# First context block loaded and split in four pieces, its key and value blocks ahead of the turn of the first layer norm

### What is the reference?

```python
def _L0_xattn_ref(latents, context, Wq, Wk, Wv, Wo):
    hidden_states = jnp.concatenate([context, latents], axis=1)
    q = (latents @ Wq).reshape(b, q_len, N_KV_HEADS, N_GROUPS, HEAD_DIM)
    k = (hidden_states @ Wk).reshape(b, kv_len, N_KV_HEADS, HEAD_DIM)
    v = (hidden_states @ Wv).reshape(b, kv_len, N_KV_HEADS, HEAD_DIM)
    scores = jnp.einsum('bqhgd,bkhd->bhgqk', q, k) * scale
    attn = jax.nn.softmax(scores.astype(jnp.float32), axis=-1).astype(q.dtype)
    out = jnp.einsum('bhgqk,bkhd->bqhgd', attn, v)
    return out.reshape(b, q_len, N_HEADS * HEAD_DIM) @ Wo
...
x = x + _L0_xattn_ref(_layernorm(x, axis=-1), ctx_4096, L0_xattn_Wq, L0_xattn_Wk, L0_xattn_Wv, L0_xattn_Wo)
...  # five more sublayers, each on the layer norm of x
```

### What does the change do?

The first context block is loaded by four transfers, one a slab, and copied and subtracted slab by slab; the first key step waits for a slab at a time. The transfer of the constants (among them the identity for the transposes) moves from second place to behind the value weights, and the second context block one place forward. In the plan of the first attention, the first layer norm becomes steps: VectorE's part (NORM) behind the weights, TensorE's transposes (XTURN) behind the first key and value steps, into another PSUM bank, ScalarE's copy (XOUT) behind the second block's. The second value step comes before the first queries instead of after, the split of the latent rows (LATENT) after them, and the third and fourth blocks are split at other places of the plan. The second attention keeps its order; its steps are renamed. The hunks left out rename a bank and share semaphores.

```diff
--- before.py
+++ after.py
@@ -122,17 +122,18 @@
         return plan
 
     if layer == 0:
-        plan = [("WK",), ("CTX", 0), ("WV",), ("CTX", 1)]
-        plan += both(keys(0)) + first_queries()[:4] + both(values(0, -1)) + first_queries()[4:] + both(values(1, -1))
+        plan = [("WK",), ("CTX", 0), ("WV",), ("K", 0), ("NORM",), ("KOUT", 0), ("CTX", 1), ("V", 0), ("XTURN",),
+                ("XOUT",), ("VOUT", 0, -1), ("V", 1), ("TURNED",)]
+        plan += first_queries()[:3] + [("VOUT", 1, -1), ("LATENT",), ("CTX", 2)] + first_queries()[3:]
         between = {}
         for c in range(4):
-            between[4 * c - 1] = ([("CTX", c + 2)] if c < 2 else []) + both(keys(c + 1))
+            between[4 * c - 1] = both(keys(c + 1)) + ([("CTX", 3)] if c == 0 else [])
             between[4 * c] = both(values(2 * c + 2, -1))
             if c < 3:
                 between[4 * c + 1] = both(values(2 * c + 3, -1))
         plan += between[-1] + opening(between)
     else:
-        plan = [("WK",), ("WV",)] + both(keys(0)) + [("NORM",)] + both(values(0, -1)) + [("TURNED",)]
+        plan = [("WK",), ("WV",)] + both(keys(0)) + [("XTURN",), ("XOUT",)] + both(values(0, -1)) + [("TURNED",)]
         plan += first_queries() + both(keys(1))
         fills = [values(1, -1), keys(2), values(2, -1), keys(3)] + [values(k, -1) for k in range(3, value_steps)]
         between = {k: both(fill) for k, fill in zip((0, 1, 3, 4, 6, 8, 10, 12, 14), fills)}
@@ -194,7 +195,10 @@
 
 SIGNALS = {
     "CTX": {},
+    "LATENT": {},
     "NORM": {},
+    "XTURN": {},
+    "XOUT": {},
     "TURNED": {},
     "COL": {},
     "WK": {"wk_hi": 1, "wk_lo": 1},
@@ -237,10 +241,13 @@
     "pe_steps": [("m_latent", 1), ("m_aT_full", 1), ("e_means", 1), ("e_logits", 1), ("e_chosen", 1),
                  ("s_dt_full", 1), ("s_cb_full", 2), ("f_logits", 1), ("f_rT_full", 1), ("f_scales", 2),
                  ("f_xT_full", 1), ("f_out_full", 1)],
-    "act_steps": [("m_sq", 2), ("m_aT_ready", 1), ("e_abs", 1), ("e_exp", 1), ("s_dt_abs", 1),
+    "act_steps": [("latent_hi", 1), ("m_sq", 2), ("m_aT_ready", 1), ("e_abs", 1), ("e_exp", 1), ("s_dt_abs", 1),
                   ("s_dt_exp", 1), ("s_a_exp", 1), ("s_dt_ln", 1),
                   ("f_sign_ready", 1), ("f_exp", 1), ("f_rT_ready", 1), ("f_os_ready", 1), ("f_xT_ready", 1)],
-    "dve_steps": [("m_var", 1), ("m_a_ready", 1), ("m_x_sum", 1),
+    "early_loads0": [("ctx_part1", 16), ("e_w2_in0", 16)],
+    "early_loads1": [("ctx_part2", 16), ("e_w2_in1", 16)],
+    "early_loads2": [("ctx_part3", 16), ("e_w2_in2", 16)],
+    "dve_steps": [("latent_lo", 1), ("m_var", 1), ("m_a_ready", 1), ("m_x_sum", 1),
                   ("e_weighed", 1), ("e_ratio", 1), ("e_neg_max", 1), ("e_choice", 1), ("e_x_sum", 1),
                   ("bq_scaled", 1), ("bo_added", 1), ("s_dt_u", 1), ("s_cb_ready", 2),
                   ("f_neg_max", 1), ("f_inv", 1), ("f_routing", 1),
...
@@ -463,12 +470,12 @@
 
         def ln_act(act, n):
             act.wait_ge(*reach("xln_turned", n + 1))
-            nc.scalar.activation(xlnT[:], banks[:, PV_BANK, :], ACT.Copy).then_inc(sem("xlnT_ready"), 1)
+            nc.scalar.activation(xlnT[:], banks[:, NORM_BANK if n else MAX_BANK, :], ACT.Copy).then_inc(sem("xlnT_ready"), 1)
 
         def ln_pe_turn(pe, n):
             pe.wait_ge(*reach("xln_ready", n + 1))
             for c in range(DC):
-                mm = pe.transpose(banks[:, PV_BANK, c * P:(c + 1) * P], xln[:, c * P:(c + 1) * P], ident)
+                mm = pe.transpose(banks[:, NORM_BANK if n else MAX_BANK, c * P:(c + 1) * P], xln[:, c * P:(c + 1) * P], ident)
             mm.then_inc(sem("xln_turned"), 1)
 
         def ln_pe(pe, n):
@@ -485,27 +492,44 @@
 
 
         def ctx_load(sp, n):
-            sp.dma_start(scores[:, 4 * n:4 * n + 4, :], a["ctxT"][:, 512 * n:512 * (n + 1)]
-                         .rearrange("(c p) n -> p c n", p=P)).then_inc(sem(f"ctx_in{n}"), 16)
-
-        def ctx_act(act):
+            if n:
+                sp.dma_start(scores[:, 4 * n:4 * n + 4, :], a["ctxT"][:, 512 * n:512 * (n + 1)]
+                             .rearrange("(c p) n -> p c n", p=P)).then_inc(sem(f"ctx_in{n}"), 16)
+                return
+            for c in range(DC):
+                sp.dma_start(scores[:, c, :], a["ctxT"][c * P:(c + 1) * P, 0:512]
+                             ).then_inc(sem(f"ctx_part{c}" if c else "ctx_in0"), 16)
+
+        def latent_act(act):
             act.wait_ge(*reach("xlnT_ready", 1))
-            nc.scalar.activation(ctx_hi[:, :, CTX:KMAX], xlnT[:], ACT.Copy).then_inc(sem("ctx_hi"), 1)
+            nc.scalar.activation(ctx_hi[:, :, CTX:KMAX], xlnT[:], ACT.Copy).then_inc(sem("latent_hi"), 1)
+
+        def latent_dve(dve):
+            dve.wait_ge(*reach("latent_hi", 1))
+            nc.vector.tensor_tensor(ctx_lo[:, :, CTX:KMAX], xlnT[:], ctx_hi[:, :, CTX:KMAX].bitcast(F32),
+                                    ALU.subtract).then_inc(sem("latent_lo"), 1)
 
         def ctx_act_block(act, n):
-            act.wait_ge(sem(f"ctx_in{n}"), 16)
-            nc.scalar.activation(ctx_hi[:, :, 512 * n:512 * (n + 1)], scores[:, 4 * n:4 * n + 4, :], ACT.Copy).then_inc(sem("ctx_hi"), 1)
-
-        def ctx_dve(dve):
-            dve.wait_ge(*reach("ctx_hi", 1))
-            nc.vector.tensor_tensor(ctx_lo[:, :, CTX:KMAX], xlnT[:], ctx_hi[:, :, CTX:KMAX].bitcast(F32),
-                                    ALU.subtract).then_inc(sem("ctx_lo"), 1)
+            if n:
+                act.wait_ge(sem(f"ctx_in{n}"), 16)
+                nc.scalar.activation(ctx_hi[:, :, 512 * n:512 * (n + 1)], scores[:, 4 * n:4 * n + 4, :], ACT.Copy
+                                     ).then_inc(sem("ctx_hi"), 1)
+                return
+            for c in range(DC):
+                act.wait_ge(*reach(f"ctx_part{c}" if c else "ctx_in0", 16))
+                nc.scalar.activation(ctx_hi[:, c, 0:512], scores[:, c, :], ACT.Copy).then_inc(sem("ctx_hi"), 1)
 
         def ctx_dve_block(dve, n):
-            dve.wait_ge(*reach("ctx_hi", n + 2))
-            k = slice(512 * n, 512 * (n + 1))
-            nc.vector.tensor_tensor(ctx_lo[:, :, k], scores[:, 4 * n:4 * n + 4, :], ctx_hi[:, :, k].bitcast(F32),
-                                    ALU.subtract).then_inc(sem("ctx_lo"), 1)
+            if n:
+                dve.wait_ge(*reach("ctx_hi", DC + n))
+                k = slice(512 * n, 512 * (n + 1))
+                nc.vector.tensor_tensor(ctx_lo[:, :, k], scores[:, 4 * n:4 * n + 4, :], ctx_hi[:, :, k].bitcast(F32),
+                                        ALU.subtract).then_inc(sem("ctx_lo"), 1)
+                return
+            for c in range(DC):
+                dve.wait_ge(*reach("ctx_hi", c + 1))
+                nc.vector.tensor_tensor(ctx_lo[:, c, 0:512], scores[:, c, :], ctx_hi[:, c, 0:512].bitcast(F32),
+                                        ALU.subtract).then_inc(sem("ctx_lo"), 1)
 
 
         def per_head(ap, n, w):
...
@@ -583,7 +608,9 @@
                 def between(n):
 
                     if L == 0:
-                        for block in {1: (0,), 4: (1,), 7: (2, 3)}.get(n, ()):
+                        if n == 3:
+                            sp.dma_start(const[:], a["const"]).then_inc(sem("const_in"), 16)
+                        for block in {1: (0,), 3: (1,), 7: (2, 3)}.get(n, ()):
                             ctx_load(sp, block)
                     elif n == RING:
 
@@ -646,10 +673,12 @@
 
                 def visit(e, t):
                     kind = e[0]
-                    if kind == "NORM":
-                        ln_pe_turn(pe, 3)
+                    if kind == "XTURN":
+                        if self.layer == 0:
+                            pe.wait_ge(*reach("const_in", 16))
+                        ln_pe_turn(pe, self.norm)
                     elif kind == "TURNED":
-                        pe.wait_ge(*reach("xlnT_ready", 4))
+                        pe.wait_ge(*reach("xlnT_ready", self.norm + 1))
                     elif kind in ("QA", "QB", "QC"):
                         if kind == "QA":
                             self.q_bank = bank_for(self.work_bank(t), "q_col", t.at("q_col") + 1)
@@ -669,10 +698,16 @@
                             pe.wait_ge(self.sem("wk_lo"), t.at("wk_lo"))
                         o, w = self.key_part(c)
                         if self.layer == 0 and t.local("K") < 5:
-                            pe.wait_ge(*reach("ctx_lo", c + 2 if c < 4 else 1))
-                        three_passes(pe, dst[:, 0:w],
-                                     [(wk_hi[:, d, :], wk_lo[:, d, :], ctx_hi[:, d, o:o + w], ctx_lo[:, d, o:o + w])
-                                      for d in range(DC)]).then_inc(self.sem("k_full"), 1)
+                            if c < 4:
+                                pe.wait_ge(*reach("ctx_lo", DC + c if c else 1))
+                            else:
+                                pe.wait_ge(*reach("latent_lo", 1))
```

(39 more changed lines are left out.)

### What does the profiler show before the change?

The page is one execution under the profiler, slowest core; times in us unless marked ns, Lnnn a source line. Parts: engine busy times, 40 slices in busy tenths (PEclk is TensorE's granted clock), DMA queues, the critical chain, the costliest instruction groups (busy, mean ns, idle before and its releaser), DMA issues.

```text
span 1285.4 us, 17189 instructions
## 1 busy us (share of the span) xinstructions
PE 1218.6 (95%) x6016; PEld 887.7 (69%) x6016; DVE 716.0 (56%) x1325; ACT 616.3 (48%) x1248; POOL 447.2 (35%) x367
## 2 busy tenths in 40 slices
PE   5999999999999897999999999999999778999996
PEld 5966767866655565697678678767864577787872
DVE  3476675366574353335644563465366277787882
ACT  3454463444553253334443543354445158787861
POOL 0043463334466000002332433243244115656550
PEclk9999999999999898999999999999999799999997
DMA  7012022022014537011110120202017168888810
GB/s 273 1 34 74 2 74 82 1 66 74 1 33 137 167 96 262 25 51 34 42 49 14 61 91 1 74 10 82 9 33 270 40 225 288 301 296 297 293 49 8
DMA packets 73232, 129.20 MB, mean 101 GB/s; under 512 B 6696, under 2 KB 17195, under 8 KB 72892
## 3 DMA queue, kind: packets, MB, share of 16 engines
q1 hardware_dynamic: 73148, 128.11, 30.2%
HBM read 127.77 MB, written 0.33 MB: 100 GB/s over the span
## 4 chain that ended last, share of the span: by engine, by line
PE 90%; DVE 5%; ACT 3%; issue 2%; POOL 0%; DMA 0%; POOLq 0%; SPq 0%; DVEq 0%; ACTq 0%
PE banks L720 17%; PE banks L481 12%; PE banks L482 12%; PE banks L483 12%; PE banks L747 5%; PE banks L660 4%; PE banks L1507 4%; PE banks L1567 4%; PE banks L1028 2%; PE banks L1547 2%; PE banks L526 2%; PE banks L709 1%; PE banks L737 1%; PE banks L1532 1%; PE banks L1533 1%
## 5 line engine op out<-in xcount | busy, mean ns | idle before, releaser
L965 POOL TENSOR_TENSOR total<-total,scores 128x512 f32<-128x512 f32 x237 | 307.4, 1297 | 287.7 <-ACT scores L816 276.9
L896 DVE TENSOR_TENSOR top<-top,banks 128x512 f32<-128x512 f32 x248 | 170.3, 687 | 271.7 <-ACT scores L811 270.4
L811 ACT ACTIVATE scores<-banks 128x512 f32<-128x512 f32 x264 | 157.4, 596 | 260.3 <-PE banks L483 258.0
L720 PE MATMUL banks<-scores,values 128*128 128x512 f32 x528 | 268.3, 595 | 1.8 <-ACT scores L816 1.8
L816 ACT ACTIVATE scores<-scores 128x512 f32<-128x512 f32 x264 | 165.2, 629 | 106.9 <-DVE scores L915 105.7
L915 DVE TENSOR_TENSOR scores<-scores,banks 128x512 f32<-128x512 f32 x264 | 177.1, 680 | 4.2 <-PE banks L709 3.5
L481 PE MATMUL banks<-q_hi,k_hi 128*128 128x512 f32 x264 | 165.0, 625 | 2.7 <-DVE q_lo L829 2.0
L720 PEld LDWEIGHTS banks<-scores,values 128*128 128x128 f32 x528 | 98.5, 189 | 36.5 <-ACT scores L816 9.3
L481 PE MATMUL banks<-wv_hi,ctx_hi 128*128 128x256 f32 x392 | 122.7, 313 | 0.0
L1744 POOL TENSOR_TENSOR gate_lo<-s_w,gate_hi 128x512 fp32r<-128x512 f32 x64 | 93.3, 1487 | 68.0 <-ACT gate_hi L1687 68.0
L483 PE MATMUL banks<-wv_hi,ctx_lo 128*128 128x256 f32 x392 | 110.8, 283 | 0.0
(11 more groups left out here) (268 smaller groups left out, 1995.4 us busy)
## 6 DMA issues: line engine op xcount, KB each, us to landing
s_w<-s_in SPq DMA_DIRECT2D x36, 1024.0 KB, 6.0
ring<-Wq SPq DMA_DIRECT2D x64, 256.0 KB, 3.9
ring<-Wo SPq DMA_DIRECT2D x64, 256.0 KB, 3.4
s_w<-s_out SPq DMA_DIRECT2D x16, 1024.0 KB, 5.7
m_wo<-m_wo SPq DMA_DIRECT2D x32, 256.0 KB, 2.9
s_acum<-acum_rows SPq DMA_DIRECT2D x16, 512.0 KB, 6.1
e_w<-e_w SPq DMA_DIRECT2D x6, 1024.0 KB, 9.6
scores<-ctxT SPq DMA_DIRECT2D x4, 1024.0 KB, 10.8
```

Of the source, the lines that this page charges most:

```text
L720: pe.matmul(banks[:, OUT_BANKS[g % 2], :], values[:, tile, kv * P:(kv + 1) * P], scores[:, u % SLOTS, :], start=(tile == 0), stop=(tile == ...
L811: nc.scalar.activation(scores[:, u % SLOTS, :], banks[:, u % SCORE_BANKS, :], ACT.Copy).then_inc(self.sem("s_kept"), 1)
L896: ins = nc.vector.tensor_tensor(top[:], top[:], s, ALU.max)
L965: ins = nc.gpsimd.tensor_tensor(total[:], total[:], s, ALU.add)
```

### How long did it take before?

| | |
|---|---|
| time, median of 3 runs (lowest to highest) | 1288.79 us (1287.33 to 1288.84) |
| the profiled execution's own time | 1287.14 us |
| its span in the profile | 1285.4 us |
| TensorE (PE) busy | 1218.6 us, 95% of the span |
| VectorE (DVE) busy | 716.0 us, 56% |
| ScalarE (ACT) busy | 616.3 us, 48% |
| share of TensorE in the chain that ended last | 90% |

### What did the forecast say?

TensorE was taken to bound the kernel once started: 7.8 us gained at its first product, less 0.6 us for transposes and 0.7 us for the queries' wait, net 6.5 us, giving 1282.3 us, range 1280.3 to 1285.4.

### Did it help?

Run time stayed within half a per cent, down by 0.31%.

The changed kernel takes 1283.58 us (median of 7 runs, 1281.05 to 1286.11); the kernel before, run beside it, 1287.46 us (7 runs, 1286.62 to 1288.84). The ratio is 0.9969, 95% interval 0.9957 to 0.9981: faster by 0.31%, some 3.9 us. The profiled execution took 1283.48 us, with a span of 1281.7 us (before 1285.4 us): 3.7 us less.

What follows compares the result with a forecast made beforehand.

Steps and rivals of the forecast that it cites:

- Main cause: Whole kernel: TensorE bounds it once started, so the end moves with its first product, less what new gaps cost.
- the start of the first product: Opening, TensorE: first product needs a quarter of the block, starting near 7.0 us instead of 14.8 us, 7.8 us gained.
- the landing of the first piece: Opening, load queue: first context piece, third in the queue, issued near 1.65 us, lands at 5.3 to 5.7 us.
- The wait for the queries: Before first scores: queries' low part queues on VectorE behind the third block's subtraction (2.29 us), holding them 0.7 us.
- The transposes: Opening, TensorE: the layer norm's four transposes move from idle time into the busy stream, costing 0.6 us.
- wait for the norm: Opening: layer norm, ready at 7.63 us before, is wanted only after two blocks of products and should be ready.
- the gain of the opening: Opening to end: net 6.5 us should reach the end, as TensorE has 90% of the chain that ended last.
- The rival: Opening: pieces land late and bunched, ScalarE and VectorE give the gain back as gaps; about 1287.5 us, no separate chance.

### Why was the prediction right, and which terms were off?

The forecast was faster by 6.5 us, at 1282.3 us within 1280.3 to 1285.4 us. Measured were 1283.58 us and a gain of 3.9 us (ratio 0.9969, 0.9957 to 0.9981). That the time is only 1.3 us off and the gain 2.6 us is luck: the forecast started from 1288.79 us, and the kernel before, run beside the changed one, took 1287.46 us.

**Main cause, as forecast.** TensorE sets the pace from its first product on, so the end moves with that product. It started at 14.81 us, behind a copy of 1.89 us and a subtraction of 2.29 us over the whole first context block, and starts at 8.97 us now, behind one quarter of each. Of the 5.84 us, 2.98 us are the earlier start of the first copy (7.46 instead of 10.44 us, where ScalarE came from the norm and the key weights), and 2.86 us the shorter way from there to the product (1.51 instead of 4.37 us). Both halves of the change are needed for that. With the new order alone, the block whole, the first product came at 14.28 us and the kernel took 1288.65 us, no gain (ratio 1.0008, 0.9998 to 1.0017): the block is usable only when all of it has landed (9.90 us) and passed both engines. With the pieces alone, in the old order, the product came at 12.70 us and the kernel took 1285.69 us (0.9984, 0.9976 to 0.9993): the piece had landed near 8.1 us and waited on ScalarE until 11.05 us, behind the norm's copy, which itself waited for the transposes until 9.36 us. The two parts alone move the product by 0.53 and 2.11 us, together by 5.84 us. Most of the gain comes only when both obstacles go. The new order is itself two things, the place of the constants in the queue and the place of the norm in the plan, which no run separates.

**The mis-sized term: the start of the first product.** The prediction put it near 7.0 us and the gain there at 7.8 us. It was 8.97 us and 5.84 us. The step that failed is the landing of the first piece: taken as 5.3 to 5.7 us, because the key weights had landed 4.0 us after their issue in the same place of the queue, but ScalarE's first copy, which waited for that piece, started at 7.46 us. The queue moved only 131 to 197 GB/s between 4 and 6 us, and 385 GB/s or so from 8 us on. What is ahead of the piece matters: with the 256 KB of latent rows moved out of its way the first copy started at 5.10 us, the first product at 6.60 us, and the kernel took 1281.35 us (0.9954, 0.9941 to 0.9968, which overlaps with the interval of the changed kernel). The order of the landings agrees with the Trainium skill, page "DMA: Bandwidth & Descriptors", section "Queues, rings and completion order", by which each DMA engine consumes descriptors in the order of its ring. But the landing also scatters: in a run whose loads up to the pieces were unchanged the copy started at 6.42 us, so about 1 us of the miss may be chance. The slow stretch itself is not explained.

**The wait for the queries, right in kind.** It was put at 0.7 us and was 1.08 us. With the third block's split moved behind the queries' low part, this wait went, and the first scores came 17.34 us after the first product instead of 18.84 us; 1.25 us of that lie in the second block's keys and the wait behind them, the rest in a quicker start of TensorE.

**The transposes, put too high.** They were put at minus 0.6 us in the stream. The four together last 0.60 us, but they overlap with the product behind them, which started 0.36 us after the first of them (16.92 and 17.28 us). There was no wait for the norm, as forecast.

**Terms that the sum did not have: the slow start and the clock.** TensorE runs its first products 0.43 us apart and later ones of the same form 0.23 us apart. The slow stretch weighed 0.60 us less in the changed kernel (first keys and queries 8.59 us against 9.19 us), which the forecast did not have.

The forecast had the gain of the opening reach the end. It was 4.78 us at the first scores and 3.7 us at the end. 0.95 us went at the opening of the last head group, where TensorE pauses for 1.50 and 0.72 us, with four transposes and eight one-column products between the pauses, in both kernels alike. Before, the granted clock stayed at 1.00 behind the pauses; in the changed kernel it was 0.76 over 7 us, with one pair of 512-column products at 2.08 us instead of 1.12 us. Of the two levels, 2.4 and 1.2 GHz, the lower one was granted for part of this stretch. The same drop is in the profile of each of the three runs that kept the new order (that pair at 2.08, 2.08 and 1.51 us), and not in the one that kept the old; that the order causes it is not shown. Each profile is one execution, and executions of one kernel differ by more than this drop, which is worth 0.0013 of the mean clock (0.24 of 7 us in a span of 1281.7 us). Of 21 executions of the kernel before, six had a mean granted clock of 0.978, as the profiled one (median 1286.8 us), and 13 had 0.976 (median 1288.2 us); the changed kernel's seven lay between 0.973 and 0.978. So the 0.95 us belong to this pair of profiles, and how much of the gain of 3.9 us the clock took in the medians stays open. The Trainium skill, page "TensorE: Matmul & The Clock Gate", section "What's actually happening", says that the window of the clock's monitor runs freely and does not restart with the kernel. By that the same pauses could fall otherwise in the window; no run here tests it.

**The rival, of which only "late" came true.** It had the pieces land late and in a bunch, and ScalarE and VectorE give the gain back as gaps, at 1287.5 us. Late they were: ScalarE took up the first at 7.46 us instead of 5.3 to 5.7 us. But they landed 5.8 to 6.2 us after their issues, so about as far apart as they were issued; the four copies followed without a wait (2.64 us together), and TensorE, once started, waited only the 1.08 us named before the first scores.

In sum, from the rows: 5.84 us at the first product, less 1.06 us to the first scores (18.84 against 17.78 us), less 0.95 us of clock, is 3.83 us, against 3.7 us in the spans. The 1.06 us are 1.33 us of keys and wait and 0.36 us of transposes, less 0.60 us of the slow start and 0.03 us in the values.

### What carries over to other kernels?

Where the bottleneck engine works without a pause after its first product, find everything that this product waits for, in order, and cut all of it: a smaller first piece is worth less behind an in-order engine that is busy with something else, and a freed engine is worth little with a large first piece (here 0.16%, nothing, and 0.31% for both together). A transfer's time to land is not a constant to be copied from a neighbour in the queue; what is queued ahead of the first piece is worth a look, as a load that is needed late may stand first. A gain in the opening need not reach the end whole, even where the work in between is the same, so it is to be followed through the trace. One profile is one execution: before a clock drop in it is laid to the change, look how far the mean clock differs between executions of the same kernel.

### What did the runs show of the hardware?

The first transfers are slow and uneven: four 256 KB pieces took about 6 us each to land, and the first copy behind the first of them started at 7.46 us in one profile and 6.42 us in another, with the same loads ahead. Cutting the 1 MB block in four cost no landing time that these profiles show: the copy of the whole block started at 9.90 us, and ScalarE began the last of the four copies before 9.5 us. TensorE ran 512-column products 0.43 us apart at its start and 0.23 us apart later; the quicker pace came with the twelfth product in the changed kernel, with the tenth in another run of nearly the same plan, and after all twelve in the kernel before. And the same two pauses of TensorE, 1.50 and 0.72 us, were followed by the full clock in one kernel and by a drop to 0.76 over 7 us in another.
